# Composed tiles in one go, clears bank by bank, and W2 and the constants in eight pieces

**Profile.** One profiled execution on the slowest core, in us unless ns is written; L12 is line 12 of the kernel. 1 busy time (PEld: TensorE's weight loads), 2 busy tenths in 40 slices (PEclk: granted clock), 3 DMA queues, 4 the chain that ended last, 5 costly groups with the idle time before them and its releaser, 6 DMA issues.

```text
span 498.2 us, 6651 instructions
## 1 busy us (share of the span) xinstructions
PE 469.9 (94%) x2230; PEld 300.5 (60%) x2231; DVE 293.2 (59%) x571; ACT 195.0 (39%) x349; POOL 101.8 (20%) x116
## 2 busy tenths in 40 slices
PE   7989859999999999999999999997899999999995
PEld 2434324544555555876766675674666688788884
DVE  5877658989898989675103579876123115542323
ACT  1878673444434432474026122674222014242000
POOL 0000535668666640000000240000000060000000
PEclk9999999999999999999999999999899999999999
DMA  8959797777787872999978799669987550200011
GB/s 246 427 210 373 297 298 234 261 238 251 249 263 236 268 235 84 402 341 366 360 295 325 302 324 357 261 278 379 387 330 289 198 170 1 84 1 1 21 43 43
DMA packets 29206, 121.20 MB, mean 243 GB/s; under 512 B 4282, under 2 KB 7306, under 8 KB 24686
## 3 DMA queue, kind: packets, MB, share of 16 engines
q1 hardware_dynamic: 17518, 92.33, 48.7%
q0 software_dynamic: 7856, 24.91, 16.2%
q10 hardware_dynamic: 3792, 3.43, 2.2%
HBM read 113.85 MB, written 6.82 MB: 242 GB/s over the span
## 4 chain that ended last, share of the span: by engine, by line
PE 78%; DMA 11%; DVE 4%; ACT 2%; issue 2%; DVEq 1%; another core or an unknown queue 1%; SPq 0%
PE ps L1375 16%; PE ps L1270 14%; PE ps L1430 12%; DMA basis<-in_basis 11%; PE ps L1235 10%; PE ps L1468 9%; PE ps L1316 5%; PE ps L1317 4%; PE ps L1413 3%; ACT CT L641 2%; PE ps L1201 1%; PE ps L1260 1%; DVE X L897 1%; PE ps L1213 1%
## 5 line engine op out<-in xcount | busy, mean ns | idle before, releaser
L1270 PE MATMUL ps<-X 128*128 128x512 f32 x158 | 74.7, 614 | 0.2 <-issue 0.2
L668 ACT ACTIVATE rhi<-x 128x512 fp32r<-128x512 f32 x79 | 47.2, 632 | 69.1 <-DVE x L954 44.2
L1235 PE MATMUL ps<-basis,sel 128*32 128x512 f32 x496 | 59.6, 601 | 6.5 <-DMA basis<-in_basis 5.9
L599 POOL DMA_INDIRECT X<-u_rows,esrc x40 | 43.1, 1078 | 79.9 <-DMA u_rows<-X 52.2
L608 POOL DMA_DIRECT2D X<-w_layer x32 | 16.8, 655 | 206.7 <-DMA w_layer<-ev 206.7
L961 DVE SCALAR_TENSOR_TENSOR rlo<-x,rhi 128x512 fp32r<-128x512 f32 x79 | 50.8, 685 | 2.1 <-ACT rhi L668 2.1
L1468 PE MATMUL ps<-Xr,CT_r 128*128 128x512 f32 x200 | 47.0, 389 | 0.0
L1270 PEld LDWEIGHTS ps<-X 128*128 128x128 f32 x158 | 29.2, 196 | 28.9 <-issue 28.0
L599 POOL DMA_INDIRECT x_sb<-u_rows,esrc x39 | 40.7, 1043 | 17.8 <-issue 10.0
L1468 PEld LDWEIGHTS ps<-Xr,CT_r 128*128 128x128 f32 x200 | 37.5, 188 | 7.8
L1106 DVE SCALAR_TENSOR_TENSOR Xr<-ps,gate,Xr 128x512 fp32r<-128x512 f32 x20 | 14.9, 750 | 45.1 <-ACT Xr L765 45.1
(11 more groups left out here) (219 smaller groups left out, 748.0 us busy)
## 6 DMA issues: line engine op xcount, KB each, us to landing
basis<-in_basis SPq DMA_DIRECT2D x29, 2048.0 KB
X<-in_eaT SPq DMA_DIRECT2D x20, 256.0 KB
basis<-in_basis SPq DMA_DIRECT2D x8, 512.0 KB
X<-w_layer POOLq DMA_DIRECT2D x32, 128.0 KB, 3.0
w_layer<-ev SPq DMA_DIRECT2D x13, 256.0 KB
X<-in_WhhT SPq DMA_DIRECT2D x3, 1024.0 KB, 13.5
basis_apart<-in_basis SPq DMA_DIRECT2D x1, 2048.0 KB, 19.0
X<-in_WihT SPq DMA_DIRECT2D x2, 1024.0 KB, 10.5
```

Of the source, the lines that this page charges most:

```text
L599: nc.gpsimd.indirect_dma_start(gat[e % GATHERS], None, t["u"][:, :], bass.IndirectOffsetOnAxis(ap=esrc[:, e:e + 1], axis=0)).then_inc(gat_ ...
L668: nc.scalar.activation(rhi[:, u % 2, s], pre[:, s], ACT.Relu).then_inc(hi_ready, 1)
L1235: mm = pe.matmul(bank[32 * g:32 * g + 32], sel[:, layer, s], held[:, g, s2], start=(s == 0), stop=(s == 3), tile_position=(0, 32 * g))
L1270: pe.matmul(ps[:, EA_BANKS[s]], eaT[:, u % 2, s * P:(s + 1) * P], W1bT, start=True, stop=True).then_inc(ea_done, 1)
```

**Starting point.**

- time, median of 3: 498.3 us (497.96 to 501.95)
- the profiled execution: its own time: 500.03 us
- its span: 498.2 us
- TensorE busy: 469.9 us (94%)
- VectorE busy: 293.2 us (59%)
- ScalarE busy: 195.0 us (39%)
- DMA: 121.20 MB, mean 243 GB/s
- granted clock, 60 to 70 us: 1.00
- granted clock, 70 to 75 us: 0.82
- granted clock, 75 to 81 us: 0.87

**Reference program.**

```python
m_in = concatenate([h[src], edge_attr], axis=1)
m = relu(m_in @ W1.T + b1) @ W2.T + b2
agg = segment_sum(m, dst, num_segments=625)
h_new = gru(agg, h)
x = layernorm(x + h + batchnorm(h_new))
w = einsum('rb,bio->rio', att, basis)          # 30 bases of 512x512, 2 relations, 2 layers
msg = where(edge_type == 0, gate0 * x[src] @ w[0], gate1 * x[src] @ w[1])
out = segment_sum(msg, dst) + x @ root + bias  # relu behind the first layer
x = layernorm(x + out)
```

**Patch.** Four things are changed. The two halves of an early composed tile are multiplied one behind the other, behind groups 5, 9 and 13 (before: one half behind each of groups 6 and 7, 11 and 12, 16 and 17); the products of nodes and the attributes are moved to other groups to fit. The last count group is copied out by VectorE, not ScalarE. The five banks are cleared one by one inside the first unit, behind its attributes, each when it is free. W2 and the four constant rows are loaded as eight pieces among the basis pieces of the edge stage, and the store of the last node products stands behind a basis load.

```diff
-EARLY_AT = (6, 11, 16)
-ATTRIBUTES_AT = (13, 14, 15)
-SOURCE_AT = {1: (1, 2), 2: (3, 4), 3: (5, 8), 4: (9, 10)}
-SOURCE_DONE = {2: (0, 1), 4: (2,), 8: (3,), 10: (4,)}
+EARLY_AT = (5, 9, 13)
+ATTRIBUTES_AT = (15, 16, 17)
+SOURCE_AT = {1: (1, 2), 2: (3, 4), 3: (7, 8), 4: (11, 12)}
+SOURCE_DONE = {2: (0, 1), 4: (2,), 8: (3,), 12: (4,)}
...
-            for n in range(NT - 2, NT):
-                store_sources(n)
             load_attributes(0)
+            store_sources(NT - 2)
             for c in range(APART + 1, EARLY * SLOTS):
                 load_basis(sp, c)
-            sp.wait_ge(basis_used, APART // 2 + 1)
-            for i, a in enumerate(t["bn"]):
-                sp.dma_start(bn_rows[:, i], a.broadcast_to([P, H])).then_inc(const_in, 16)
-            sp.dma_start(W2T[:], t["W2T"]).then_inc(w2_in, 16)
+            store_sources(NT - 1)
...
                 for g in range(4):
                     load_attributes(plain + 4 * half + g)
+                    if half == 0:
+                        sp.dma_start(W2T[:, g], t["W2T"][:, g]).then_inc(w2_in, 16)
+                    else:
+                        sp.dma_start(bn_rows[:, g], t["bn"][g].broadcast_to([P, H])).then_inc(const_in, 16)
...
             for w in range(WINS):
-                act.wait_ge(ct_acc, w + 1)
+                if w < WINS - 1:
+                    act.wait_ge(ct_acc, w + 1)
...
             dve.wait_ge(ct_acc, WINS)
+            w = WINS - 1
+            at = slice(WIN * (w % FOLD), WIN * (w % FOLD + 1))
+            for q in range(FOLD):
+                dve.tensor_copy(CT[at, w // FOLD, q * SPAN:(q + 1) * SPAN], ps[WIN * q:WIN * (q + 1), w % 3, 0:SPAN])
+            dve.tensor_copy(win_cnt[:, w:w + 1], ps[:, w % 3, SPAN:SPAN + 1]).then_inc(last_drained, 1)
...
                 for i in range(EARLY):
-                    if w in (EARLY_AT[i], EARLY_AT[i] + 1):
-                        compose_early(i, w - EARLY_AT[i])
+                    if w == EARLY_AT[i]:
+                        compose_early(i, 0)
+                        compose_early(i, 1)
...
+            def clear_sums():
+
+                pe.wait_ge(early_drained, EARLY)
+                for n in (3, 4, (WINS - 3) % 3, (WINS - 2) % 3, (WINS - 1) % 3):
+                    if n == (WINS - 3) % 3:
+                        pe.wait_ge(ct_drained, WINS - 2)
+                    if n == (WINS - 2) % 3:
+                        pe.wait_ge(ct_drained, WINS - 1)
+                    if n == (WINS - 1) % 3:
+                        pe.wait_ge(last_drained, 1)
+                    pe.matmul(ps[:, n], zer[:, 0:P], zer, start=True, stop=True)
...
                 attributes(u + 1, 2)
+                if u == 0:
+                    clear_sums()
                 sums(u, span)
...
-            pe.wait_ge(ct_drained, WINS)
-            pe.wait_ge(early_drained, EARLY)
             pe.wait_ge(wins_ready, 1)
-            for n in range(NT):
-                pe.matmul(ps[:, n], zer[:, 0:P], zer, start=True, stop=True)
             attributes(0, UNIT - 1)
```

More of the change, by code:

```diff
@@ L392, in gnn_kernel @@
         ct_drained = sem("ct_drained")
+        last_drained = sem("last_drained")
         u_acc = sem("u_acc")
@@ L637, in _ @@
             for w in range(WINS):
-                act.wait_ge(ct_acc, w + 1)
[L639 to L643, removed]
+                if w < WINS - 1:
+                    act.wait_ge(ct_acc, w + 1)
+                    at = slice(WIN * (w % FOLD), WIN * (w % FOLD + 1))
+                    for q in range(FOLD):
+                        nc.scalar.copy(CT[at, w // FOLD, q * SPAN:(q + 1) * SPAN],
+                                       ps[WIN * q:WIN * (q + 1), w % 3, 0:SPAN])
+                    nc.scalar.copy(win_cnt[:, w:w + 1], ps[:, w % 3, SPAN:SPAN + 1]).then_inc(ct_drained, 1)
                 for n in SOURCE_DONE.get(w, ()):
@@ L685, in _ @@
                     k = u - (UNITS - 8)
-                    act.wait_ge(w2_in, 16)
+                    act.wait_ge(w2_in, 16 * KT)
                     nc.scalar.copy(W2_hi[:, k], W2T[:, k]).then_inc(w2_hi_ready, 1)
```

**Effect.** The changed kernel took 507.46 us (median of 10 runs, 505.75 to 509.97) against 501.34 us for the kernel before (10 runs, 496.74 to 503.77) beside it. Some 6 to 7 us are lost. The profiled execution took 508.48 us, with a span of 506.7 us.

What follows compares the result with a forecast made beforehand. The edge stage was taken as bound by TensorE, so moving its start should reach the end. The terms summed as -3.5 + 2.5 + 1.5 - 0.5 = 0 us, giving 498 us, range 493.5 to 503 us.

Steps and rivals of the forecast that it cites:

- the wait for the second tile's second half: In the counts: TensorE waits about 3.7 us for the late-landing half where it waited 1.21 us, a loss of 2.5 us.
- the worst case: Counts and first gathers: a 6 us second-tile wait lowers the clock, a late node-product store delays gathers several us; 504 us.
- The gain of the clears and of VectorE's copy: Joint before the edge stage: up to 3.8 + 1.6 us taken back, some 2 us returned by VectorE's chain; gain about 3.5 us.
- a matter of load: The simultaneous stop of 3.25 us may shrink with less being loaded then: gain of 0 to 3 us, counted as 0.5.
- its sentence on the slower side: Strongest way to slower: 6 us second-tile wait, falling clock, late node-product store delaying first gathers by several us; 504 us.
- The tail bound by VectorE and ScalarE: Six count groups behind the third tile, where VectorE and ScalarE need more per group than TensorE's 0.9 us: loss about 1.5 us.
- moving W2 would cost nothing: Edge stage: W2's move costs nothing, as the stage has slack in DMA.

**Why the prediction was wrong.**

The measured time, 507.46 us against 501.34 us, lies above the range of 493.5 to 503 us, and the kernel is slower by 1.4% where no change was forecast.

**The main cause is the wait for the second tile's second half.** The prediction had the wait itself right: about 3.7 us forecast, 3.56 us in the trace. The step that failed is its price. In the prediction's sum it cost only what it added to TensorE's idle time: 3.7 us less the 1.2 us that stood there before, 2.5 us. With the loads of just that tile cut to half, and everything else of the change in place, the wait was gone and the kernel took 499.21 us, a ratio of 0.9988 to the kernel before in place of 1.0141. So the wait carries all of the loss, 7 to 8 us, about twice its own length. (That run also moves 2 MB less, but apart from this wait TensorE waited for no load in the counts of the changed kernel.) By the two traces 5.1 us of it lie in the counts, which end at 66.1 us without the wait and at 71.2 us with it: the wait of 3.56 us, and 1.3 us by which the next 16 products are longer, 3.23 us and not 1.92. The other 2.8 us lie at the joint, between the last count product and the first sums of the edge stage, where the later start met a longer stop of VectorE (5.69 us, not 2.63).

**The fall of the clock was named only as part of the worst case.** From 42 to 51 us the granted clock was 0.82 in the mean, and in 70 to 86 us it was 0.66 to 0.69. Each of these stretches is a mix of 2.4 and 1.2 GHz, and each had idle time of TensorE in it or ahead of it. In the kernel before, a gap of 3.77 us had already been followed by eight attribute products of 5.14 us, where later units take 3.52 us for eight, so slow products behind the new gap had to be expected in the sum. The Trainium skill, in "TensorE: Matmul & The Clock Gate", Part 1, describes a clock gate with these two levels that follows how busy TensorE has been recently; the 3.23 us against 1.92 us of like products agree with it. But such a fall is no fixed price. In the traces of two variants of the changed kernel, one with later gathers held back and one with fewer gathers ahead, the same wait was 3.70 and 3.78 us long, the granted clock from 42 to 52 us was 1.00 all the same, and the 16 products took 1.93 and 1.92 us.

**The gain of the clears and of VectorE's copy, forecast at 3.5 us, was sized too high.** With the order of the counts and of the stores put back, so that only these parts and the W2 pieces were left, the kernel took 498.55 us, a ratio of 0.9974 (0.993 to 1.0017): 1.3 us at the mean, not told from zero, with 3.5 us at the far end of the interval. The wait of 3.77 us ahead of the clears is gone in that trace, but ahead of its copy of the last count group VectorE stood idle for 3.67 us, and TensorE for 5.02 us. This is a stop of VectorE and ScalarE at the same time, with nothing on the core that the profile shows as its releaser. The kernel before had it inside its counts (3.25 us); now it had moved to the joint. The prediction took it for a matter of load, and booked 0.5 us of gain for it. The traces speak against that: in the changed kernel it was 5.69 us on VectorE and 4.43 us on ScalarE, with 201 GB/s moved from 72 to 78 us, against 412 GB/s from 60 to 64 us in the kernel before. With 6.4 us for the wait (7.6 less the 1.2 us of waiting that stood there before) in place of 2.5, and 1.3 us for this gain in place of 3.5, the prediction's sum gives a loss of 6.1 us, near the 6 to 7 us measured.

**What that stop hangs on is shown in part.** It comes while gathers follow each other without a pause. With the fifth and later gathers held until the counts were done, or with four gathers ahead in place of eight, VectorE's copy started within 1.2 us of the last count product, not 6.8 us behind it, and the joint took 7.5 and 7.4 us, not 14.4. With the node products and stores put back and the halves still paired, the first eight gathers were over 11.8 us before the counts ended, and there too the joint took 7.4 us. Neither way of spacing the gathers is a cure. Held gathers bring the stop back at 79.8 us, and the kernel took 504.67 us; four gathers ahead leave TensorE waiting for row sums later, and it took 522.07 us. The slow clock is not the cause of the stop: when it came back with the gathers held, the granted clock was 1.00. Why a run of gathers holds up what waits for TensorE was not found.

**The price of the late store of the node products stays open.** The kernel before with only that store put behind the third tile's load took 505.23 us, a ratio of 1.0113, but there the late gathers also met 2 MB of constants and W2, which the changed kernel loads elsewhere. The prediction named the late gathers in its sentence on the slower side, together with a wait of 6 us. In the changed kernel they began 8 us later, at 61.94 us, and VectorE did not wait for their rows. With the half-size loads they began at 56.80 us and nothing was lost. So 5.1 of the 8 us are a consequence of the same wait, since the last node products stand behind the second tile on TensorE; the rest is their own move to a later group and the place of the store.

**The tail bound by VectorE and ScalarE, priced at 1.5 us, is not contradicted.** Whole tiles without the wait end the counts at 66.1 us; halves apart end them at 65.4 us, with a wait of 0.97 us for a load among them. So the pairing as such costs 0.7 us, or up to 1.7 us if that wait would otherwise have been gained in full. That moving W2 would cost nothing agrees with the edge stage, which takes 121.3 us against 121.5 us.

**What to carry to other kernels.**

A wait that a new order brings into a tightly coupled pipeline can be dearer than its length, here about twice: price it with the slower products that may come behind it, with the idle time of the other engines, and with whatever starts later for it, and compare each new point of use with the landing time of its load. Pull a computation forward only as far as its buffers let the load go out earlier too; here the two loads went out only 3 to 4 us sooner while the second half was wanted some 7 us sooner. And before a wait at a joint is booked as a gain, look for stops just ahead of it: one of them may slide into the gap, as it did here when the wait ahead of the clears was taken away.

**What the runs showed of the hardware.**

- While eight or more gathers ran nearly in a row, most of them about 0.95 us with 0.30 us between them, engines that waited only for TensorE started far behind the end that TensorE's row shows. It was 6.8 us in the changed kernel (11 gathers in a row, 61.94 to 76.5 us), 4.7 us with the order of the counts put back, 3.7 us with the half-size loads. With at most four in a row up to then it was 1.1 us, all of it VectorE's own work. Where eight gathers ran mostly while TensorE itself waited for a load, no such stop is seen. The Trainium skill, in "Perfetto Trace Analysis", "Tensor Engine Instruction (MATMUL, LD_WEIGHTS)", says that a product's end in the profile is estimated, while the semaphore is updated once PSUM has acknowledged the write. So the row's end can be early, and these traces agree that the two can lie apart; they do not show what parts them.
- A store of 256 KB issued 0.4 us behind a load of 2 MB on the same queue landed 10.3 us after its issue, and the gather that waits for it started after 11.1 us. In the changed kernel, where the load had been issued 7.7 us ahead of the store, it landed after 2.9 us and the gather started after 3.8 us. The Trainium skill, in "DMA: Bandwidth & Descriptors", "Two DMAs through the same engine are not ordered", states that the descriptors within one queue of one DMA engine start in order, which agrees.
- A wait of 3.6 to 3.8 us on TensorE was followed by a lower granted clock in one trace and not in two others: the next 16 like products took 3.23 us after 3.56 us of wait, and 1.93 and 1.92 us after 3.70 and 3.78 us.
- One queue's program order can turn a delay of one engine into another's: SyncE, held by a late store, issued a load 7.4 us later than in the changed kernel, and TensorE waited 7.36 us for it.
